# All eight gated tiles between the attention's steps, both inner layers as block products

## What was changed

Gate and up of all eight tiles run between the attention's steps. Their result goes to `h_s` in HBM, and no inner layer runs there any more. The weights of gate and up stay in the on-chip memory, and the ring is gone. After the attention the first inner layer runs for all eight tiles as seven block products, each with its input loaded from `h_s`, and then the second as before. The sums of blocks of the first inner layer's weights are made in place by GpSimd. Fewer weights are staged and checked at the start, and one of the four branches on the check goes.

```diff
...
-STREAM = 12
-PIECES = STREAM + KH + 2
-
+GATED = KH // 2
+LATER = 2 * KH + 2
+UNITS = KH * TILES
...
+LAYER_RUNS = TILES
+RUNS = 2 * LAYER_RUNS
+
+
+RAW_CHECKED = {("p", 7): 0, ("p", 9): 1, ("e", 0): 2, ("e", 3): 3}
+SUMS_CHECKED = {("p", 8): 0, ("e", -3): 1, ("e", 2): 2, ("e", 5): 3}
+LAST_CHECKED = {("e", 5): 0, ("e", 6): 1}
+SUMS_SAVED = (("p", 8), ("e", -3), ("e", 1), ("e", 4))
+LATE_LOADED = (("p", 5), ("p", 5), ("p", 9), ("e", 0))
...
-FRONT_ROOM = [(("p", P1_STEPS[0], "first"), 2, 1), (("p", P1_STEPS[0], "after_a1"), 1, 1),
-              (("p", P1_STEPS[0], "after_a2"), 1, 1),
-              (("p", P1_STEPS[0], "after_back1"), 2, 1), (("p", P1_STEPS[0], "after_back2"), 2, 0)] + \
-             [(("p", i, place), gates, hidden) for i in P1_STEPS[1:]
-              for place, gates, hidden in (("after_a1", 1, 1), ("after_a2", int(i in (0, 1, 2, 3, 7, 8)), 0), ("after_q", int(i != 2), 1 + (i == 0)),
-                                           ("after_back1", 1, 1), ("after_back2", int(i in (3, 7)), 0))] + \
-             [(("e", i, place), gates, hidden) for i in range(-3, 0)
-              for place, gates, hidden in (("after_den", 4 if i == -3 else 2, 2 if i == -3 else 1), ("after_z", 2, 1), ("after_num1", 2, 1),
-                                           ("after_num2", 2, 1), ("after_back", 2, 1))]
+FRONT_ROOM = [(("p", P1_STEPS[0], "first"), 2), (("p", P1_STEPS[0], "after_a1"), 1), (("p", P1_STEPS[0], "after_a2"), 1),
+              (("p", P1_STEPS[0], "after_back1"), 2), (("p", P1_STEPS[0], "after_back2"), 2)] + \
+             [(("p", i, place), units) for i in P1_STEPS[1:]
+              for place, units in (("after_a1", 1), ("after_a2", 0), ("after_q", 2 if i < 5 else 1), ("after_back1", 1),
+                                   ("after_back2", 0))] + \
+             [(("e", i, place), units) for i in range(-3, 0)
+              for place, units in (("after_den", 2), ("after_z", 2), ("after_num1", 1), ("after_num2", 1),
+                                   ("after_back", 2))]
...
+            def save_u(n):
+                j, m = divmod(n, KH)
+                sp.wait_ge(s["gated"], n + 1)
+                sp.dma_start(h_s[j][:, m, :], hout[n % HOUT][:]).then_inc(s["u_saved"][n % HOUT], 16)
...
+            def load_h(t, half):
+
+                if t == 0:
+                    front_done(sp)
+                    sums_kept(sp)
+                    sp.wait_ge(s["checked"], checks_before("sums", HB - 1) + 2)
+                elif half == 0:
+                    sp.wait_ge(s["u_lo"], NP * (t - 1) + 1)
+                    sp.wait_ge(s["x_f"], 4 * (t - 1) + 3)
                 else:
-                    sp.wait_ge(s["u_lo"], X_BEFORE + NP * last + 6)
-                    sp.wait_ge(s["x_f"], 4 * last + 4)
+                    sp.wait_ge(s["u_lo"], NP * (t - 1) + 6)
+                    sp.wait_ge(s["x_f"], 4 * (t - 1) + 4)
+                if t >= LAYER_RUNS:
+                    for i in range(len(RESULTS)):
+                        sp.wait_ge(s["h_saved"][i], H_BEFORE + 16 * (t - LAYER_RUNS + 1))
                 part = slice(half * HB, (half + 1) * HB)
-                sp.dma_start(uf[:, part, :], h_s[j][:, part, :]).then_inc(s["h_in"][half], 16)
+                sp.dma_start(uf[:, part, :], h_s[t % LAYER_RUNS][:, part, :]).then_inc(s["h_in"][half], 16)
...
+            load_h(1, 0)
+            for t_ in range(LAYER_RUNS):
                 if t_ > 0:
                     save_result(t_ - 1, 3)
-                save_sums2(t_)
-                load_xg(FRONTED + t_ + 1, xg2)
-                for k in range(3):
-                    save_result(t_, k)
-                load_late2(t_ + 1)
-            save_sums2(BLOCK_RUNS - 1)
-            load_block(1, 0)
-            save_result(BLOCK_RUNS - 2, 3)
-            load_block(1, 1)
-            load_h(0, 0)
-            load_h(0, 1)
-            load_block(1, 2)
-            for k in range(len(RESULTS)):
-                save_result(BLOCK_RUNS - 1, k)
-                load_block(1, 3 + k)
-            sp.wait_ge(s["bits_max"], 4)
+                load_h(t_ + 1, 1)
+                if t_ % 2 == 0:
+                    save_sums2(t_ // 2)
+                if t_ == LAYER_RUNS - 1:
+                    for p in range(3):
+                        load_block(1, p)
+                save_result(t_, 0)
+                save_result(t_, 1)
+                if t_ == LAYER_RUNS - 1:
+                    load_block(1, 3)
+                    load_block(1, 4)
+                load_h(t_ + 2, 0)
+                save_result(t_, 2)
+                if t_ % 2 == 1 and t_ // 2 + 1 < HB:
+                    load_late2(t_ // 2 + 1)
+            load_block(1, 5)
+            load_block(1, 6)
+            save_result(LAYER_RUNS - 1, 3)
...
+            def late_sums(u, buf, checks):
+
+                pool.wait_ge(s["checked"], checks)
+                a11, a12, a21, a22 = (buf[:, i // 2, i % 2 * TOK:(i % 2 + 1) * TOK] for i in range(4))
+                before = len(IN_PLACE) * u
+                pool.tensor_tensor(a22, a21, a22, ALU.add).then_inc(s["s_sum"], 1)
+                pool.tensor_tensor(a21, a11, a21, ALU.subtract).then_inc(s["s_sum"], 1)
+                pool.wait_ge(s["s_sum"], before + 1)
+                pool.tensor_tensor(a11, a22, a11, ALU.subtract).then_inc(s["s_sum"], 1)
+                pool.wait_ge(s["s_sum"], before + 3)
+                pool.tensor_tensor(a12, a12, a11, ALU.subtract).then_inc(s["s_sum"], 1)
+
+            def sums_at(*where):
+                if where in RAW_CHECKED:
+                    u = RAW_CHECKED[where]
+                    late_sums(u, late[u % 2], checks_before("raw", u) + 2)
...
-                    if hidden:
-                        e.wait_ge(s["h1_mm"], g + 1)
-                        e.wait_ge(s["h_saved"][m % HOUT], 16 * (g // HOUT))
-                        e.activation(hout[m % HOUT], front_bank[bank_use(n) % 3], ACT.Gelu, scale=par("h1_s", m)) \
-                            .then_inc(s["h1_gelu"], 1)
-                        if m == 3 and j + 1 < FRONTED:
-                            high_of_xg(j + 1, xg1_hi, xg1)
-                    else:
-                        e.wait_ge(s["gate_mm"], g + 1)
-                        e.wait_ge(s["gated"], max(g - 1, 0))
-                        e.wait_ge(s["h_saved"][2 + m % 2], 16 * (KH // HOUT) * j)
-                        e.activation(silu1[:, m % 2, :], front_bank[bank_use(n) % 3], ACT.Silu, scale=par("w1_s", m)) \
-                            .then_inc(s["silu_d"], 1)
-                        if j == 0 and m >= 1:
-                            high_of_u(m - 1)
-                        if j == 0 and m == KH - 1:
-                            high_of_u(m)
+                    j, m = divmod(n, KH)
+                    e.wait_ge(s["gate_mm"], n + 1)
+                    e.wait_ge(s["gated"], max(n - 1, 0))
+                    e.activation(silu1[:, n % 2, :], front_bank[2 * n % 3], ACT.Silu, scale=par("w1_s", m)) \
+                        .then_inc(s["silu_d"], 1)
+                    if m == 3 and j + 1 < TILES:
+                        high_of_xg(j + 1)
...
-                    j, hidden, m, g = unit(n)
-                    if not hidden:
-                        e.wait_ge(s["up_mm"], g + 1)
-                        e.wait_ge(s["silu_d"], g + 1)
-                        e.wait_ge(s["u_hi"], max(g - 1, 0))
-                        e.wait_ge(s["u_lo"], max(g - 1, 0))
-                        e.scalar_tensor_tensor(out=full1[:, m % 2, :], in0=front_bank[(bank_use(n) + 1) % 3],
-                                               scalar=par("w2_s", m), in1=silu1[:, m % 2, :],
-                                               op0=ALU.mult, op1=ALU.mult).then_inc(s["gated"], 1)
-                        e.wait_ge(s["gated"], g + 1)
-                        e.wait_ge(s["h1_mm"], KH * j)
-
-                        if j == 0:
-                            check_half(m)
-                        if j > 0:
-                            e.tensor_copy(u1_hi[:, m, :], full1[:, m % 2, :]).then_inc(s["u_hi"], 1)
+                    e.wait_ge(s["up_mm"], n + 1)
+                    e.wait_ge(s["silu_d"], n + 1)
+                    if n >= HOUT:
+                        e.wait_ge(s["u_saved"][n % HOUT], 16 * (n // HOUT))
+                    e.scalar_tensor_tensor(out=hout[n % HOUT][:], in0=front_bank[(2 * n + 1) % 3],
+                                           scalar=par("w2_s", n % KH), in1=silu1[:, n % 2, :],
+                                           op0=ALU.mult, op1=ALU.mult).then_inc(s["gated"], 1)
...
+            for t_ in range(RUNS):
+                r, more = t_ - LAYER_RUNS, t_ + 1 < RUNS
+                if r >= 1:
+                    scale_half(r - 1, 1)
                 if more:
                     combine(t_ + 1, 1)
                     low_part(t_ + 1, 0)
-                scale_half(r - 1, 0)
+                if r >= 1:
+                    scale_half(r - 1, 0)
                 if more:
```

(193 more changed lines are left out.)

642 lines of the change are left out of this document (198 added, 444 removed).

## The computation

```python
xn = _layernorm(x, axis=-1)
...
x = x + _dwconv(x...) ; xn = _ln(x) ; act_res = silu(xn @ actp_w + actp_b) ; xi = silu(_dwconv(xn @ in_w + in_b))
qk = xi @ qk_w + qk_b ; q, k = elu(..) + 1 ; kv = k_rope^T v / n ; attn = (q_rope kv) z + _dwconv(v)
x = shortcut + attn * act_res @ out_w + out_b ; x = x + _dwconv(x)
mlp = gelu(_ln(x) @ fc1_w + fc1_b) @ fc2_w + fc2_b          # 256 -> 1024 -> 256
...
h = silu(xn @ w1.T * w1_s) * (xn @ w2.T * w2_s)             # gate and up, 256 -> 1024, ternary weights
h = gelu(h @ h1.T * h1_s)                                   # first inner layer, 1024 x 1024
h = gelu(h @ h2.T * h2_s)                                   # second inner layer, 1024 x 1024
ffn = h @ w3.T * w3_s                                       # down, 1024 -> 256
```

## Baseline

| | |
|---|---|
| time, median of 3 runs | 1039.66 us (1038.39 to 1040.2) |
| span of the profiled execution | 1037.1 us |
| TensorE busy | 1003.7 us, 97% |
| VectorE, ScalarE, GpSimd busy | 750.3 us (72%), 603.2 us (58%), 239.8 us (23%) |
| the first matmul of gate and up, between the attention's steps | starts at 40.34 us |
| the first matmul of gate and up after the attention | starts at 595.72 us |
| TensorE's granted clock | full throughout, by the profile |
| HBM traffic | 122.39 MB read, 66.06 MB written |

### Profiler output for the unedited kernel

The page is one execution under the profiler, slowest core; times in us unless marked ns, Lnnn a source line. Parts: engine busy times, 40 slices in busy tenths (PEclk is TensorE's granted clock), DMA queues, the critical chain, the costliest instruction groups (busy, mean ns, idle before and its releaser), DMA issues.

```text
span 1037.1 us, 17189 instructions
## 1 busy us (share of the span) xinstructions
PE 1003.7 (97%) x6628; PEld 900.4 (87%) x6628; DVE 750.3 (72%) x965; ACT 603.2 (58%) x875; POOL 239.8 (23%) x221
## 2 busy tenths in 40 slices
PE   3999999999999999999999999999999999999998
PEld 3778887888777788888899989989999999999998
DVE  6884688544647869988876586876878977877665
ACT  4778667667526375566655555555547554665444
POOL 3344255232603100000000131331301322112210
PEclk9999999999999999999999999999999999999999
DMA  8989715868686645534302773325593323222310
GB/s 309 415 251 341 242 67 204 299 186 246 216 336 205 206 140 201 183 102 155 130 21 82 262 266 102 102 82 183 179 380 132 123 82 123 92 82 84 111 42 22
DMA packets 68802, 181.20 MB, mean 175 GB/s; under 512 B 5056, under 2 KB 26176, under 8 KB 65088
## 3 DMA queue, kind: packets, MB, share of 16 engines
q1 hardware_dynamic: 68720, 180.08, 50.2%
HBM read 122.39 MB, written 66.06 MB: 182 GB/s over the span
## 4 chain that ended last, share of the span: by engine, by line
PE 70%; DVE 6%; issue 4%; ACT 3%; DMA 1%; POOL 0%; DVEq 0%; ACTq 0%
PE pr L2295 43%; PE pr L207 13%; PE pr L2491 9%; PE pr L2442 1%; DVE xp_lo L2023 1%; DMA h_s<-u 1%; PE pr L200 1%; PE pr L2273 1%; PE pr L193 1%; ACT u L1448 1%; DVE x L1574 1%; PE pr L2435 0%; PE pr L2424 0%; DMA h_s<-silu 0%; DVE u L2029 0%
## 5 line engine op out<-in xcount | busy, mean ns | idle before, releaser
L2295 PE MATMUL pr<-xp_hi,wb 128*128 128x256 f32 x1344 | 315.7, 280 | 1.9 <-DVE u L2029 0.9
L2295 PE MATMUL pr<-xp_lo,wb 128*128 128x256 f32 x1344 | 315.0, 279 | 0.0
L2295 PEld LDWEIGHTS pr<-xp_hi,wb 128*128 128x128 f32 x1344 | 252.0, 187 | 4.0 <-issue 4.0
L2295 PEld LDWEIGHTS pr<-xp_lo,wb 128*128 128x128 f32 x1344 | 253.2, 188 | 0.0
L2295 PE MATMUL pr<-u_hi,ring 128*128 128x512 f32 x256 | 102.4, 400 | 1.8 <-POOL u_lo L952 1.0
L2295 PE MATMUL pr<-u_lo,ring 128*128 128x512 f32 x256 | 100.0, 391 | 0.0
L1432 ACT CAST xp_hi<-tf 128x1024 fp32r<-128x1024 f32 x48 | 50.3, 1048 | 56.3 <-PE pr L2295 19.9
L2023 DVE TENSOR_TENSOR xp_lo<-tf,xp_hi 128x1024 fp32r<-128x1024 f32 x48 | 61.8, 1288 | 19.5 <-ACT xp_hi L1432 19.4
L2491 PE MATMUL pr<-wf_hi,h_hi 128*128 128x256 f32 x256 | 74.5, 291 | 0.0
L2491 PE MATMUL pr<-wf_lo,h_hi 128*128 128x256 f32 x256 | 71.5, 279 | 0.0
L2491 PE MATMUL pr<-wf_hi,h_lo 128*128 128x256 f32 x256 | 71.4, 279 | 0.0
(11 more groups left out here) (232 smaller groups left out, 2491.0 us busy)
## 6 DMA issues: line engine op xcount, KB each, us to landing
ring<-w_s SPq DMA_DIRECT2D x42, 512.0 KB, 7.4
uf<-h_s SPq DMA_DIRECT2D x16, 1024.0 KB, 5.2
wb<-s_s SPq DMA_DIRECT2D x8, 1024.0 KB, 9.4
wb<-w_s SPq DMA_DIRECT2D x6, 1024.0 KB, 10.6
vw<-v_s SPq DMA_DIRECT2D x8, 514.0 KB, 7.6
xt<-x SPq DMA_DIRECT2D x8, 512.0 KB, 6.6
xn_s<-xh SPq DMA_DIRECT2D x8, 512.0 KB, 8.4
stage<-w_gated SPq DMA_DIRECT2D x2, 2048.0 KB, 13.3
```

Of the source, the lines that this page charges most:

```text
L2295: return e.matmul(bank, w.bitcast(dt), v_.bitcast(dt), start=first, stop=last, skip_group_check=True)
```

## On the chip

New time over old: 1.0591, so slower.

The changed kernel takes 1100.56 us (1099.05 to 1103.04, four runs) against 1039.59 us: ratio 1.0591, 95% interval 1.0574 to 1.0608. That is 61 us slower, where 1034 us was forecast.

A forecast was written before the change was run, and what follows sets the result against it. The prediction took TensorE, working 97% of the span, to bound the kernel. 1039.7 - 13 (matmuls) + 6 (attention waits) + 2 (block runs and hand-overs) - 1 (opening) gave about 1034 us, range 1023 to 1047.

The forecast's parts named there:

- TensorE has 13 us less to do, all of it on the path: Whole kernel: 117 us of plain first inner layer go, 104 us of block runs come; TensorE does about 13 us less.
- The attention's stage shrinks by some 58 us, less 5 to 7 us of waits: Attention's stage: filler falls from 768 to 512 matmuls, saving some 58 us, against 5 to 7 us of new TensorE waits.
- The case named as the strongest way to the other side: Attention steps bound by VectorE and ScalarE chain: stage shrinks 40 us, not 58; about 1046 us; chance of slower 0.27.
- The new evictions: Attention's filler: each gate and up pair, 8 matmuls or 1.8 us, brings a silu of 0.69 us and product of 0.74.
- 1 to 2 us at the block runs and hand-overs: New block runs and the two hand-overs: VectorE does about 22 of each 26 us, so 1 to 2 us allowed.
- The shorter opening gives back 1 us: Kernel's opening: the shorter load may give back 1 us.

## Afterwards

### Why the prediction was wrong

The main cause: the attention's stage hardly gets shorter when filler, the matmuls of the gated branch between the attention's steps, leaves it, though TensorE was busy for 98.5% of it (546.72 of 555 us). Filler stands in its first part, up to about 375 us. There the attention's own work, in its order on ScalarE, VectorE, GpSimd and TensorE, takes about the same time with less filler, and what the filler leaves turns into waits and into matmuls at a lower granted clock. The change took the first inner layer of four tiles out of that nearly free room and put it, at full price, behind the attention. The number that shows it: with half of the plain hidden units' matmuls left out of the kernel before (58 us of TensorE's time), the kernel took 1030.7 us instead of 1039.1, 8 us less. With three quarters of all filler matmuls left out of the changed kernel (88 us) it took 1093.4 us instead of 1100.6, 7 us less. Behind 375 us, where no filler stands, the stage is bound by TensorE's work: it is busy for 211.8 of 212 us in these two kernels as in the kernels before and after.

The account of the profiled executions (1037.1 and 1101.3 us): the attention's stage ended at 594.2 instead of 595.7 us, 1.5 us less. Behind it four runs of block products came in (4 x 26.1 = 104 us) and gate and up of four tiles went out (256 matmuls every 0.228 us, 58 us), +46 us. A further 20 us were lost there. Together 64 us.

Point by point:

- "TensorE has 13 us less to do, all of it on the path": the sizes were right (plain layer 117 us, block runs 104 us), the second half was wrong. The 117 us lay in a stage where TensorE's work is nearly free, the 104 us lie where it is not. This is the step that failed. 97% busy says that an engine has little idle time over the whole kernel; it doesn't say that the stage gets shorter when its work does.
- "The attention's stage shrinks by some 58 us, less 5 to 7 us of waits": it shrank by 1.5 us. TensorE's idle time between 35 and 590 us rose from 8.3 to 45.8 us, and about 20 us more went to matmuls at the lower clock (granted clock 0.96 on the mean where it had been 1.00). The case named as the strongest way to the other side, steps bound by their chain through VectorE and ScalarE, was what happened, but its size was off: it allowed 40 us of shrinking. The time was to fall by 6 us and the profiled span rose by 64; some 52 of these 70 us lie in this step, the other 18 behind the attention.
- The new evictions were priced by their durations (silu 0.69 us, product 0.74 us). What they cost comes from their place in ScalarE's order: three banks hold 12 matmuls of gate and up, 2.9 us, and then TensorE waited up to 4.4 us for a silu that stood behind exponentials, norms and two table loads of 1.28 us each. With the second unit of each step moved one place earlier the kernel took 1088.1 us, 12.4 us less; with silu and product done on 8 of 512 columns 1088.2 us. So this is a second cause of about 12 us, not the main one; how far the two changes would add up was not tried. When the filler matmuls were brought back to 768 by doing the gates twice, the stage ended at 612.0 us, 16 us later than with the old filler of the same length.
- "1 to 2 us at the block runs and hand-overs": about 20 us. TensorE's idle time behind the attention rose by 8 us (14.3 against 6.3 us), with waits of 2.5, 3.2 and 3.3 us where each layer starts. After each the clock was lower: 0.83 and 0.66 in the 10 us stretches from 604 and 614 us, and 0.73 from 830 us, some 8 us in all by the missing share of the clock. And the block products follow each other every 118.1 ns (1185 in 140 us, never idle) where it was 116.5 ns (1202), 7 us over 4096 matmuls. Added up they make 23 us for the 20: the last two are estimates, and somewhat high. Moving ScalarE's copy and VectorE's weight test out of the way of the first waits gave 1102.1 us, no gain: the wait of TensorE passed to the sum behind the next run's preparation.
- "The shorter opening gives back 1 us": TensorE's first matmul starts at 9.94 us instead of 9.53, and it idles 19.1 us of the first 50 instead of 19.4. Nothing.

The lower clock comes with the waits here. With three quarters of the filler left out it was 0.88 over the stage (0.80 up to 375 us, 1.00 behind it); with the doubled gates, which filled the waits, 0.99. The Trainium skill says the same in "TensorE: Matmul & The Clock Gate", Part 1: "the default state is throttled, and activity releases the throttle." By that rule, filler that is taken from TensorE makes the other matmuls slower; the trace agrees. It is one reason why less filler gains so little. How much of the 58 us would have been saved at a full clock is open, as no run holds the clock up without work. So the filler's room is shown to be nearly free with the clock that goes with it; that the attention's own work would take as long at a full clock is not shown.

What single link of the attention's chain holds the stage is also open. With half of the old hidden matmuls gone TensorE waited most for the norm's output (13.8 us in 7 waits) and the low part made from it (6.4 us); in the changed kernel for silu (21.7 us). That points to ScalarE's order. Less evicting work points the same way, to ScalarE and VectorE: in the changed kernel it (silu and product on 8 columns) brought the end of the stage forward by 13.9 us, 88 us fewer matmuls by 5.2 us. But no run shortened the attention's own work.

### What to carry to other kernels

Before work is moved out of a stage where it serves as filler, find out what it costs there: leave half of it out and see if the stage gets shorter. If it doesn't, it is free, and moving it to a stage bound by the same engine costs its full time, even when its form there is an eighth cheaper. Look at the part in which the filler stands by itself, as a mean over the stage hides it. Between fillers of the same engine take the one with most matmuls for each bank and each eviction (16 us here, at the same number of matmuls), and spread the units so that few stand in a row on the same banks (12 us here).

### What the runs showed of the hardware that was not expected

- The same block products of 256 columns, in stretches in which TensorE is never idle and the clock full, follow each other every 116.5 ns in the kernel before and every 118.1 ns after, with the same instructions. The products whose inputs changed their place in the on-chip memory (the first three of seven, and the down product) take 119.3 to 120.0 ns from start to start, the other four 116.8 ns, as all seven did before. The change swapped the regions of the inputs of these three products and of the down product. No run isolates whether the addresses do it.
- ScalarE's table load takes 1.28 us in the timeline. The Trainium skill, "ScalarE: Activation LUTs", What ACT_TABLE_LOAD costs, gives ~1283 ns for it, and the trace agrees; two of them stood in front of one silu for which TensorE waited. The page adds ~1380 ns of drain for every switch to a different set. No such time stands in the trace here: ScalarE's operation before the first of the two loads ends at 180.71 us, the load starts at 180.72 us, and the exponential behind it starts at 182.02 us.
